# Four heads' denominators in four column strips, and two spreads across the partitions by DMA

### What is the reference?

```python
xn = layernorm(x)
# attention
Q = relu(xn @ Wq.T + bq) * decay          # decay = exp(-pos / n)
K = relu(xn @ Wk.T + bk) * decay
V = xn @ Wv.T + bv
KV = einsum('bhnd,bhne->bhde', K, V)
Ksum = K.sum(axis=2)
Z = 1 / (einsum('bhnd,bhd->bhn', Q, Ksum) + 1e-6)     # the denominators
s = (einsum('bhnd,bhde->bhne', Q, KV) * Z) @ Wo.T + bo
# feed-forward
xm = layernorm(xn) * ln_weight + ln_bias              # the second norm
scale = max(abs(weight))
g = silu((xm @ sign(weight).T) * scale * gamma + beta)
out = x + s * g
```

### What was edited?

The denominators' weight tile `Ks4` has one column for each of four heads in place of four. Each head's column is given as a weight of 32 equal columns, and its product is written to its own 32 partitions of PSUM, with no accumulation over the heads. ScalarE evicts all 128 partitions, and every 32nd is stored. The factor `r12` and the largest magnitude are no longer spread by TensorE: each is written to a small tensor in device memory and read back to all 128 partitions, on SyncE's queue, and VectorE takes the maximum over 128 equal rows of the second one. The FP32 products, the transpose, the product with ones, their copies out of PSUM and their waits are gone. The semaphores `rr_out`, `rr_in`, `mw_out` and `mw_in` replace `r12_mm`, `r12_ev` and `mc_mm`. The declarations and the setting of constants are left out below.

```diff
--- before.py
+++ after.py
@@ -336,7 +338,7 @@
 
                 for tt in range(2):
                     E.wait_ge(sem["den_ev"], 2 * g + tt + 1)
-                    E.dma_start(out=ap["dn"][4 * g:4 * g + 4, tt * 512:(tt + 1) * 512], in_=RB[tt][0:4, :]
+                    E.dma_start(out=ap["dn"][4 * g:4 * g + 4, tt * 512:(tt + 1) * 512], in_=RB[tt][0:128:32, :]
                                 ).then_inc(sem["dn_out"], 16)
                 E.wait_ge(sem["dn_out"], 32 * (g + 1))
                 if g:
...
@@ -392,6 +394,9 @@
                 load_x(i)
             load_max(0)
             load_max(1)
+            E.wait_ge(sem["r12"], 3)
+            E.dma_start(out=ap["rr"].rearrange("o (t p) -> (o p) t", p=128), in_=r12[:, :],
+                        allow_slow_non_contiguous=True).then_inc(sem["rr_out"], 16)
             for n in range(6, NKV):
                 g, b = divmod(n, NPB)
                 early, late = maxes(g, b)
...
@@ -401,6 +406,17 @@
                     if g < 3:
                         load_bk(g + 1)
                     load_bv(g)
+                if g == 3 and b == 0:
+                    E.wait_ge(sem["mc"], 1)
+                    E.dma_start(out=ap["mw"].rearrange("o p -> p o"), in_=maxg[:, 2 * KC:2 * KC + 1],
+                                allow_slow_non_contiguous=True).then_inc(sem["mw_out"], 16)
+                    E.wait_ge(sem["mx"], 2 * KC)
+                    E.wait_ge(sem["rr_out"], 16)
+                    E.dma_start(out=R12B[:, :], in_=ap["rr"][0:1, :].to_broadcast([128, TOWN])
+                                ).then_inc(sem["rr_in"], 16)
+                    E.wait_ge(sem["mw_out"], 16)
+                    E.dma_start(out=mxb[:, :], in_=ap["mw"][0:1, :].to_broadcast([128, 128])
+                                ).then_inc(sem["mw_in"], 16)
                 if g and b == 1:
                     den_out(g - 1)
                 if g and b == 2:
...
@@ -576,7 +590,7 @@
                     E.wait_ge(sem["den_mm"], 2 * g + tt + 1)
                     if g:
                         E.wait_ge(sem["at_o"], 8 * g)
-                    E.copy(out=RB[tt][0:4, :], in_=pt[tt][0:4, :]).then_inc(sem["den_ev"], 1)
+                    E.copy(out=RB[tt][:, :], in_=pt[tt][:, :]).then_inc(sem["den_ev"], 1)
 
             def sign2(b):
 
...
@@ -816,9 +830,7 @@
                                            op1=ALU.add).then_inc(sem["kv_ev"], 1)
                 if g:
                     E.wait_ge(sem["den_mm"], 2 * g)
-                else:
-                    E.wait_ge(sem["cst"], 5)
-                E.tensor_copy(out=Ks4[:, 0:16:5], in_=ks[:, :]).then_inc(sem["kv_ev"], 1)
+                E.tensor_copy(out=Ks4[:, :], in_=ks[:, :]).then_inc(sem["kv_ev"], 1)
 
             def absmax(i):
                 E.wait_ge(sem[f"wm{i % 2}_in"], 16 * (i // 2 + 1))
...
@@ -899,7 +911,7 @@
                 if kc:
                     E.wait_ge(sem["x2"], kc)
                 else:
-                    E.wait_ge(sem["r12_ev"], 2)
+                    E.wait_ge(sem["rr_in"], 16)
                 E.scalar_tensor_tensor(out=x2tmp[:, :], in0=XT[:, kc * SEQ:kc * SEQ + TOWN],
                                        scalar=cst[:, C_LNW + kc:C_LNW + kc + 1], in1=R12B[:, :], op0=ALU.mult,
                                        op1=ALU.mult).then_inc(sem["x2a"], 1)
...
@@ -1119,11 +1131,6 @@
                 add(E1[:, :], BY, E1[:, :], "c11")
                 if g and b == 0:
                     kv_out(g - 1)
-                if g == 3 and b == 0:
-                    for h in range(2):
-                        E.wait_ge(sem["r12_mm"], h + 1)
-                        E.wait_ge(sem["mx"], 2 * KC)
-                        E.tensor_copy(out=R12B[:, h * 512:(h + 1) * 512], in_=pt[h][:, :]).then_inc(sem["r12_ev"], 1)
                 if late:
                     trans_out(8 + 2 * n)
                     if n < 3:
...
@@ -1148,15 +1155,10 @@
                 if n:
                     E.wait_ge(sem["kvi"], n)
                 else:
-                    E.wait_ge(sem["cst"], 4)
+                    E.wait_ge(sem["cst"], 3)
                 add(v_view(Vxi), h_view(BZ), h_view(E2[:, :]), "c12")
                 if g and b == 1:
                     inverse(g - 1)
-                if g == 3 and b == 0:
-                    E.wait_ge(sem["mc_mm"], 1)
-                    E.tensor_copy(out=s11r[0:1, 0:128], in_=pt[1][0:1, 0:128]).then_inc(sem["mc"], 1)
-                    E.wait_ge(sem["mc"], 2)
-                    E.reduce_max(out=s11r[0:1, 128:129], in_=s11r[0:1, 0:128], axis=AX.X).then_inc(sem["mc"], 1)
                 if late_pair is not None:
                     pair(late_pair)
                 if n == 23:
...
@@ -1164,9 +1166,9 @@
                     E.reduce_max(out=maxg[:, 2 * KC:2 * KC + 1], in_=maxg[:, 0:2 * KC], axis=AX.X
                                  ).then_inc(sem["mc"], 1)
                 if g == 3 and b == 1:
-                    E.wait_ge(sem["mc_mm"], 2)
-                    E.tensor_copy(out=s11c[:, :], in_=pt[1][:, 128:129]).then_inc(sem["mc"], 1)
-                    E.wait_ge(sem["mc"], 4)
+                    E.wait_ge(sem["mw_in"], 16)
+                    E.reduce_max(out=s11c[:, :], in_=mxb[:, :], axis=AX.X).then_inc(sem["mc"], 1)
+                    E.wait_ge(sem["mc"], 2)
                     E.tensor_scalar(out=gsc[:, :], in0=cst[:, C_GAM:C_GAM + KC], scalar1=s11c[:, :],
                                     scalar2=None, op0=ALU.mult).then_inc(sem["mc"], 1)
             c22(NKV - 1)
...
@@ -1268,8 +1270,8 @@
                     E.wait_ge(sem["qr_in"], 64 * g)
                 for tt in range(2):
                     for i in range(4):
-                        m = E.matmul(out=pt[tt][0:4, :], lhsT=Ks4[:, 4 * i:4 * i + 4],
-                                     rhs=QR[i][:, tt * 512:(tt + 1) * 512], start=(i == 0), stop=(i == 3))
+                        m = E.matmul(out=pt[tt][32 * i:32 * i + 32, :], lhsT=Ks4[:, i:i + 1].to_broadcast([128, 32]),
+                                     rhs=QR[i][:, tt * 512:(tt + 1) * 512], start=True, stop=True)
                     m.then_inc(sem["den_mm"], 1)
 
             def kv(n, KS, Vx, first, name):
...
@@ -1356,14 +1358,6 @@
                 else:
                     E.wait_ge(sem["q_ev"], NU - 1)
                 product(BZ, s_of(0), cols(w[1]), True, False, "p5")
-                if g == 3 and b == 0:
-                    E.wait_ge(sem["r12"], 3)
-                    E.wait_ge(sem["at_o"], 16)
-                    for t in range(8):
-                        m = E.matmul(out=pt[t // 4][:, (t % 4) * 128:(t % 4 + 1) * 128],
-                                     lhsT=r12[:, t:t + 1].to_broadcast([128, 128]), rhs=idf, start=True, stop=True)
-                        if t % 4 == 3:
-                            m.then_inc(sem["r12_mm"], 1)
 
                 E.wait_ge(sem[f"wr{g % 2}2_in"], cnt)
                 if n:
...
@@ -1385,10 +1379,6 @@
                 E.wait_ge(sem[f"wr{g % 2}3_in"], cnt)
                 E.wait_ge(sem["ke5"], n + 1)
                 product(BZ, s_of(3), cols(w[3]), False, True, "p3")
-                if g == 3 and b == 0:
-                    E.wait_ge(sem["mc"], 1)
-                    E.wait_ge(sem["r12_ev"], 2)
-                    E.transpose(out=pt[1][0:1, 0:128], in_=maxg[:, 2 * KC:2 * KC + 1], identity=idf).then_inc(sem["mc_mm"], 1)
 
                 E.wait_ge(sem["s3"], n + 1)
                 E.wait_ge(sem["t3"], g + 1)
...
@@ -1399,14 +1389,7 @@
                 if late_pair is not None:
                     pair(late_pair)
                 if g and b == 0:
-                    if g == 3:
-                        E.wait_ge(sem["mc"], 2)
                     den(g - 1)
-                if g == 3 and b == 1:
-                    E.wait_ge(sem["mc"], 3)
-                    E.wait_ge(sem["den_ev"], 6)
-                    E.matmul(out=pt[1][:, 128:129], lhsT=ones[:, :], rhs=s11r[0:1, 128:129], start=True,
-                             stop=True).then_inc(sem["mc_mm"], 1)
 
             def x2_cols(kh, th):
                 return lambda k: x2T[:, (8 * kh + k) * TOWN + 512 * th:(8 * kh + k) * TOWN + 512 * th + 512]
...
```

More of the change, by code:

```diff
@@ L44 @@
        "ke1", "ke2", "ke5", "c11", "c12", "c21", "c22", "kri", "krj", "kvi", "kvj", "kv_ks", "kv_ev",
-       "r12", "r12_sq", "r12_mm", "r12_ev", "x2a", "x2",
[1 row of a table added]
        "den_mm", "den_ev", "dc_a", "dc_r", "at_num", "at_o",
-       "mx", "mc", "mc_mm", "sg1", "sg2", "tb", "ss",
+       "mx", "mc", "sg1", "sg2", "tb", "ss",
        "f1", "f2", "f3", "f4", "f5", "f6", "f7", "e1", "e2", "e5", "d11", "d12", "d22",
@@ L73, in build_program @@
     dram("rc", (KC, TOWN), kind="Internal")
+    dram("rr", (1, TOWN), kind="Internal")
+    dram("mw", (1, 128), kind="Internal")
     dram("yT", (D, TOWN), kind="ExternalOutput")
@@ L123, in build_program @@
             ("bkB0", (128, 512), F32, 2048), ("bkB1", (128, 512), F32, 2048), ("bvB", (128, 512), F32, 2048),
```

(14 more changed lines are left out.)

### What did one profiled run look like?

The page is one execution under the profiler, slowest core; times in us unless marked ns, Lnnn a source line. Parts: engine busy times, 40 slices in busy tenths (PEclk is TensorE's granted clock), DMA queues, the critical chain, the costliest instruction groups (busy, mean ns, idle before and its releaser), DMA issues.

```text
span 798.8 us, 12161 instructions; the slowest of 8 cores (785.2 to 798.8 us)
## 1 busy us (share of the span) xinstructions
PE 746.9 (94%) x3721; PEld 352.2 (44%) x3795; DVE 498.2 (62%) x742; ACT 262.5 (33%) x336; POOL 43.3 (5%) x90
## 2 busy tenths in 40 slices
PE   0699999999999999999999899999999999899896
PEld 0354444455544444444444344444444444344342
DVE  4540002898468757688667687787953434787776
ACT  3562212455411211112112112444356666311111
POOL 0021100000200000000100000000001002210000
PEclk9999999999999999999999999999999999999999
DMA  8999994550683288833696710121468975999952
GB/s 236 246 172 166 185 187 145 156 180 9 123 153 95 49 164 206 183 131 117 127 216 145 191 62 16 47 61 39 158 208 205 315 227 139 212 195 225 265 187 106
DMA packets 40525, 124.86 MB, mean 156 GB/s; under 512 B 5616, under 2 KB 6768, under 8 KB 36496
## 3 DMA queue, kind: packets, MB, share of 16 engines
q1 hardware_dynamic: 28944, 90.53, 35.9%
q0 software_dynamic: 11520, 33.56, 27.9%
HBM read 142.81 MB, written 14.81 MB: 197 GB/s over the span
## 4 chain that ended last, share of the span: by engine, by line
PE 75%; DMA 9%; DVE 8%; issue 5%; ACT 1%; SPq 1%; DVEq 0%; ACTq 0%
PE pm L1299 56%; PE pm L1248 14%; DMA yT<-outF 2%; DMA od<-QR 2%; PE kvp L1278 2%; PE pt L1235 2%; DVE m_E L829 2%; DVE XT L832 1%; DMA xf<-x 1%; DMA m_RB<-rc 1%; DMA WS<-ws 1%; DMA rc<-m_dc 1%; PE pt L1271 1%; PE pt L1260 1%; DVE m_bst L770 1%
## 5 line engine op out<-in xcount | busy, mean ns | idle before, releaser
L1299 PE MATMUL pm<-WR,SX 128*128 128x512 bf16 x498 | 120.4, 380 | 0.7
L1299 PE MATMUL pm<-WR,XT 128*128 128x512 bf16 x502 | 120.0, 379 | 0.6
L1299 PE MATMUL pm<-WT,SX 128*128 128x512 bf16 x501 | 119.5, 379 | 0.8
L1248 PE MATMUL pm<-XT,WQ 128*128 128x512 bf16 x500 | 112.7, 385 | 3.4 <-DVE XT L784 2.9
L829 DVE TENSOR_TENSOR m_E<-pm,m_E 128x512 f32<-128x512 f32 x80 | 55.1, 688 | 62.1 <-PE pm L1299 62.1
L559 ACT ACTIVATE m_KSj<-m_Kt,m_decf 128x512 bf16<-128x512 f32 x32 | 23.1, 722 | 195.9 <-DVE m_Kt L829 195.9
L1248 PEld LDWEIGHTS pm<-XT,WQ 128*128 128x128 bf16 x512 | 50.4, 99 | 63.9 <-issue 6.0
L1299 PEld LDWEIGHTS pm<-WR,SX 128*128 128x128 bf16 x512 | 50.1, 98 | 60.1 <-issue 1.1
L1299 PEld LDWEIGHTS pm<-WR,XT 128*128 128x128 bf16 x512 | 49.6, 98 | 59.7 <-issue 1.3
L1299 PEld LDWEIGHTS pm<-WT,SX 128*128 128x128 bf16 x512 | 48.4, 98 | 54.3 <-issue 2.4
L770 DVE BATCH_NORM_STATS2 m_bst<-xf 128x6 f32<-128x512 f32 x64 | 39.5, 680 | 47.9 <-DMA xf<-x 47.9
(11 more groups left out here) (137 smaller groups left out, 861.1 us busy)
## 6 DMA issues: line engine op xcount, KB each, us to landing
xf<-x SPq DMA_DIRECT2D x16, 1024.0 KB, 8.8
WM<-ws SPq DMA_DIRECT2D x32, 512.0 KB, 5.7
WS<-ws SPq DMA_DIRECT2D x15, 1024.0 KB, 6.6
WQ<-wq POOLq DMA_DIRECT2D x16, 512.0 KB, 19.3
WR<-wk POOLq DMA_DIRECT2D x16, 512.0 KB, 11.5
WR<-wv POOLq DMA_DIRECT2D x16, 512.0 KB, 14.2
m_RB<-rc SPq DMA_DIRECT2D x32, 256.0 KB, 7.5
xres<-xT SPq DMA_DIRECT2D x16, 512.0 KB, 11.8
```

The lines of the kernel that those rows point to most:

```text
L1248: m = E.matmul(out=pm[u % 4][:, :], lhsT=WQ[dq][:, kc * 128:(kc + 1) * 128], rhs=XT[:, kc * SEQ + tt * 512:kc * SEQ + (tt + 1) * 512], sta ...
L1299: m = E.matmul(out=bank, lhsT=lhs(k), rhs=rhs(k), start=(first and k == 0), stop=(last and k == 7), skip_group_check=True)
```

### How fast was the old version?

| | |
|---|---|
| median of 3 runs | 800.52 us (799.14 to 800.72) |
| span of the profiled execution | 798.8 us (cores from 785.2 to 798.8) |
| TensorE busy | 746.9 us (94%) |
| VectorE busy | 498.2 us (62%) |
| ScalarE busy | 262.5 us (33%) |
| GpSimd busy | 43.3 us (5%) |
| DMA | 124.86 MB in 40525 packets, mean 156 GB/s |
| chain that ended last | TensorE 75%, DMA 9%, VectorE 8%, issue 5% |

### What did the forecast say?

TensorE, busy for 94% of the span, was taken to bound the kernel. Savings of 3.2 us and 5.4 us (denominator strips) make 8.6 us, less 1 us for VectorE waits: 800.5 - 7.5 = 793.0 us, range 789.8 to 798.2.

### Faster or slower?

New time over old: 1.0064, so slower.

With the change the kernel takes 806.05 us (median of 6 runs, 802.38 to 813.59). The kernel before took 800.55 us beside it. The ratio is 1.0064, with a 95% interval of 1.0037 to 1.0091. The forecast was 793.0 us with a range of 789.8 to 798.2.

What follows compares the result with a forecast made beforehand.

Steps and rivals of the forecast that it cites:

- TensorE bounds the kernel where the change acts: First pass of the fourth head group: TensorE products nearly gapless, so work taken off its queue, 3.2 us besides denominators, saves time.
- The strips run side by side: Denominator products: four strips run together, a group takes 0.45 us, saving 1.36 us, 5.4 us over four; likelier, three to one.
- Everything added lies off TensorE: Whole change: it adds only small writes, two spreads made by DMA, and evictions that keep their 512 columns.
- waits on VectorE: Whole kernel: 1 us of the 8.6 us saving was allowed to go to these waits.
- The strongest way to slower: Fourth group: the factor's 512 KB spread lands after VectorE's first read at 495.28, 6 us stall, strips in turn; about 803 us.
- strips in turn: Denominator products: the four strips run one after another, their saving is zero, about 797.5 us; side by side likelier, three to one.
- The factor's write: Write of the norm's factor to device memory: counted among the small writes off TensorE, with no time of its own.

### Why was the prediction wrong?

**The main cause.** The maximum's trip through memory stands where the third group's denominators are urgent: on SyncE's queue its wait and its read come ahead of their store, and VectorE needs it in the same pass. That trip is long. On the slowest core SyncE was held for over 6 us until 128 writes of 4 bytes had landed, issued a 64 KB read that took 14.7 us, and stored the denominators right behind it; they landed 15.2 us after their issue instead of 2.4. VectorE had nothing else to do from 495.0 us into the span and waited until 504.27, and TensorE stood for 8.87 us behind it. With the wait and the read moved behind the denominators' round trip, and VectorE's use of the maximum moved from the second pass of the group to the seventh, the kernel took 793.11 us where the changed kernel took 799.28 on the same chip (ratios to the kernel before 0.9918 and 1.0007, with intervals of 0.9896 to 0.994 and 0.9974 to 1.0039). The forecast was a ratio of 0.9906.

**TensorE bounds the kernel where the change acts.** Right. The eight FP32 spreads (1.8 us), the transpose (0.4 us) and the wait for VectorE's small maximum (1.0 us) were forecast to give 3.2 us, and the strips 1.36 us in each group. From the second group's denominators to the third's, which holds all of these once, the time fell from 107.5 us (the least of the eight cores) to 103.0 us (seven of them): 4.5 us, where the sum gives 4.6.

**The strips run side by side.** Right, a bet at three to one with no row behind it, and the size nearly so. Eight products took 0.55 us instead of 1.81 us, so each group saves 1.26 us rather than 1.36, 5.0 us over four. With the strips alone the kernel took 795.63 us beside 799.45, ratio 0.9948 (0.9926 to 0.9971), which is 4.2 us. The Trainium skill, in TensorEngine Tiling (Array Packing), Key Properties, says that different tiles can load weights and multiply in parallel; by that rule the four strips overlap, and the trace agrees with its 0.55 us.

**"Everything added lies off TensorE."** This is the step that failed. It is true of the engines and false of the chain. DMA made the spreads, but on the queue that carries the denominators. And what VectorE waits for in its program order holds what TensorE needs next: the tile `Vxj` stands behind the reciprocals and the maximum and was made at 505.41. The prediction allowed 1 us for waits on VectorE. The stretch from the third to the fourth group's denominators was 104.7 to 116.6 us long on the eight cores, where the kernel with the whole trip behind the denominators has 105.1: up to 11.5 us lost. Of that 8.9 us are the wait on the slowest core. The other 2.6 us go with the clock: the next two products of eight take 3.36 and 2.80 us from start to start, where 1.73 is usual. The windows of that core show it (us in the window, then busy time of each engine, the granted clock and the DMA rate):

```profile
480.00:500.00 20.00, 17.38 (x95) 7.87 (x92) 11.47 (x14) 6.94 (x10) 0.00 (x0) 1.00 0.35 42
500.00:510.00 10.00, 3.75 (x9) 1.34 (x10) 4.11 (x10) 0.00 (x0) 0.00 (x0) 0.58 0.26 67
510.00:515.00 5.00, 5.00 (x23) 2.22 (x22) 4.13 (x5) 2.62 (x4) 0.00 (x0) 0.82 0.16 40
```

After the idle stretch the granted clock is at its lower level, 1.2 instead of 2.4 GHz, for part of the next 6 us.

**The strongest way to slower.** It was half right. It had the 512 KB spread of the factor land after VectorE's first read, with the strips in turn, at 803 us. The spread was late on some cores: on core 2 VectorE waited 3.46 us for it and TensorE 2.05 us. In the kernel with the factor's write left out, whose spread has the same size and place, it took 17.7 us on one core and TensorE stood for 9.02 us. So late spreads alone can cost as much as the late denominators. But on the slowest core of the changed kernel it landed at 487.2 and held nothing. What came late there was the denominators, which the prediction had not followed at all, since their own transfer was not changed. The strips, moreover, ran side by side. In the kernel with the maximum's trip moved whole, the same spread lands in 4.0 to 4.4 us; with only the wait and the read moved, so that the 4-byte writes stay ahead of it, in 7.2 to 10.5. So what made it late were these writes, and not its size. A small slip in the prediction's figures: its terms give 797.3 us for strips in turn before any waits, where it wrote 797.5; nothing hangs on it.

**The factor's write.** The prediction called it a small write. It took 18.0 us on the slowest core, and between 200 and 225 us that core moved 49 GB/s, where the same core moved 165 in the kernel before and 143 with the write left out. TensorE stood for 2.2 to 5.5 us on four cores between 220 and 233 us, and on none with the write left out. Yet with the maximum's trip out of the way the kernel took 794.25 us with the write and 792.85 us without, ratios 0.9917 and 0.9915, so it costs no measurable time of the slowest core. What TensorE waited for there, the profile does not show on three of the four cores. The Trainium skill, in DMA: Bandwidth & Descriptors, Specifications, says that transfers below 512 bytes are done as read-modify-write. No trace here shows that step itself; what this case's trace shows is 18.0 us for 4 KB written in pieces of 4 bytes.

**What stays open.** The wait, the read and VectorE's use of the maximum were moved together, so their shares were not measured. The traces say this much. In three traces of kernels with the read ahead of the store, two of the changed kernel and one with the factor's write left out, the store lands within 1.1 us of the read on 23 of 24 cores, after 13.0 to 15.3 us where the read took 13.0 to 14.7. With the read moved away and the 4-byte writes kept, the store lands after 4.6 to 10.3 us, and without these writes too after 2.4. So it seems to be the read, more than the few us by which the wait delays the store's issue, that makes the store late. But moving the store alone would not have been enough: on the slowest core the read landed at 501.5, and VectorE needs the maximum right behind the reciprocals, so it would have waited some 6 of the 9.28 us all the same. That is an estimate from the landing of the read; no run has this order.

Why the 64 KB read takes 4.1 to 7.0 us on some cores and 13.0 to 14.7 us on others was not tried. It is not the core's own traffic: core 3 moved at most 7 GB/s from 487 to 495 us. In the three traces there are 12 pairs of neighbouring cores (0 and 1, 2 and 3, and so on). In 11 of them one read is slow and the other is not, the slow one was issued 8 to 9 us earlier, and the two land within 0.8 us of each other, each on its own core's clock. That looks as if the neighbour's transfers held the read, which is not shown.

Nor is it shown why the changed kernel lost 0.64% in one set of runs and 0.07% in another. In the first set's trace TensorE waits for VectorE there on four cores, for 4.1 to 8.9 us; in the second on five, for 7.0 to 7.4 us on four of them and 0.9 on one.

### What carries over to other kernels?

A transfer that is "only" moved to DMA has to be followed along the queue that issues it: a wait for its landing holds every later transfer of that engine, and the one to look for is the next that something on the critical path needs. Follow it to its user as well: an engine that waits for it in program order holds what stands behind. Put the wait behind the urgent transfers and the use into a later pass; the two together took the kernel here from 799.28 to 793.11 us. The number of bytes does not give a transfer's time: in one and the same kernel 0.5 KB in 128 writes of 4 bytes took 8 to 11 us, and 512 KB spread as 128 rows of 4 KB took 4.0 to 4.4 us.

### What did the runs show of the hardware that was not expected?

- 128 writes of 4 bytes took 7 to 13 us to land, 1024 of them 11 to 19 us; while the latter were under way in the changed kernel, core 3's DMA moved 8 GB/s for about 11 us.
- A 64 KB spread of one 512-byte row to 128 partitions took 3.4 to 7.0 us on most cores, and 13.0 to 14.7 us on three or four cores in each run in which it was issued just ahead of the denominators' store. Such a store landed within 1.1 us of the spread on 23 of 24 cores.
- The 512 KB spread took 4.0 to 4.9 us with no small writes ahead of it, and 7 to 18 us behind the 128 small writes.
- Column strips with a weight of one column repeated 32 times ran eight products of 512 columns in 0.55 us, 0.07 us each.
